# Turning the x chunks by VectorE and a DRAM round trip instead of by TensorE, in a state-space layer on one core

## The chip, the core and the metric

The kernel runs on one core of one Trainium2 chip. The metric is the device time of one execution in microseconds (us). The engines of the core are TensorE (PE in the profile; PEld is its weight load), VectorE (DVE), ScalarE (ACT), GpSimd (POOL) and SyncE (SP), which here only issues DMA transfers. Every engine works through its own list of instructions in order, and the lists are tied together by semaphores: an instruction may carry a wait until a counter has reached a value.

## What is computed

A state-space layer and a feed-forward layer, each behind a layer norm and with a residual. The input is 2 sequences of 512 tokens of 512 channels. The part that matters here, from the reference (heads H = 128 of P = 64 channels, G = 8 groups, state N = 128):

```
gate, xBC, dt = split(layernorm(input) @ in_proj_w.T)
x, B, C = split(silu(causal_conv(xBC) + conv_b))
dt = softplus(dt + dt_bias);  cum = cumsum(dt * A) inside a chunk
y  = (tril(C B^T * exp(cum_i - cum_j)) * dt_j) x        # inside a chunk
y += (C * exp(cum_i)) @ state_before                    # across chunks
state = exp(cum_last) * state_before + sum_j dt_j exp(cum_last - cum_j) B_j x_j
y += D * x
out = (rmsnorm_by_group(y * silu(gate)) * norm_w) @ out_w.T
```

After it a gated feed-forward layer with low-rank terms follows. Everything is fp32.

## The kernel before, in words

**Precision.** Most products split each fp32 operand into a high and a low part and take three TensorE products of them. The low parts are worked out by VectorE and GpSimd (`w_l`, `ow_l`, `xw_l`, `gT_l`, `b_tok_l`).

**Tiles and stages.** The 128 heads go in 8 groups of 16 heads (1024 channels of x, 8 tiles of 128). The tokens go in chunks of 128: four per sequence. A *unit* is one group of one sequence, so a group is two units or eight chunks, k = 0 to 7, and c = k % 4 is the place of a chunk in its unit; there are 64 chunks, numbered K = 8g + k. The kernel goes through one *slot* per chunk. While a unit's four chunks run, TensorE also projects the 18 tiles of the next unit: 5, 5, 5 and 3 in the four slots. A slot lasts 25.6 us, the fourth of a unit 17.0 us, a whole group 187.65 us.

**A slot on TensorE** (line numbers of the profile): `inside` (L1788, the product of the scores with x), `square_total` of the chunk before (L1862), `new_state` (from `xw_h`, `xw_l`), then the projections (`project`, L1712 to L1714, 12 products a tile), with the two `out_half` of the chunk before among them (L1846 high, L1836 low rows, L1829 low weights). Between projections stands `turn_x` (L1762): x comes from the convolution with channels on the partitions (`x_chr`), and the products need tokens there, so 8 transposes put the next chunk into the two PSUM banks `xt`. `match` (C B^T) and `across` follow.

**A slot on VectorE**: `add_skip` (D * x, L1436), `add_state` (L1475), `gated` (L1449), `scale_x` (L1404: `xdt` = turned x times dt, read from `xt`), `accumulate` (L1487: the output, waits for GpSimd's `rstd`), `scale_across` (L1425), `scores` (L1412, L1415), and the convolution's `taps` (L1385), three for each projected conv tile, which set the bank of that tile free: a projection waits for the bank of the second tile ahead of it. In the first slot of a group (k = 0) VectorE also makes `ow_l` (L1391) for the group's 8 output weight tiles and fades the state (L1458).

**GpSimd**: `xw` = `xdt` times the decay to the chunk's end (`weigh_x`, L725), `xw_l` (L733), `gT_l` (L738, waits for nothing but ScalarE), sums of squares (L744 to L748), `w_l` (L704), `rstd` (L753). In the fourth slot of a unit the order is `gT_l`, `xw`, the sums, `xw_l`.

**SyncE** issues all transfers of the loop in one queue, in the order of the program: in each slot four `decay` loads (L481) for the next chunk, two `ec` loads (L487), the weights `w_raw` (L455), and at the start of a unit `par`, `cols` and `cdec` (L472 to L476); around the start of a group also eight `ow_raw` (L469). The order is written out by hand in the loops.

Of the kernel before, what the change touches and what calls it, by code (L numbers as in the profile page):

```python
# [10 lines left out]
P = 128  # L11
# [21 lines left out]
PIECE = KT * P  # L33

# [90 lines left out]
def build(nc, x_in, wp_in, ow_in, wdt_in, par_in, dt_bias_in, a_log_in,  # L125
# [3 lines left out]
    cols_dram = nc.dram_tensor("cols_scratch", (GROUPS, BATCH, P, UNIT_COLS), F32, kind="Internal").ap()  # L129
    cdec_dram = nc.dram_tensor("cdec_scratch", (BATCH, GROUPS, GH * SC), F32, kind="Internal").ap()  # L130

    with ExitStack() as ctx:
# [41 lines left out]
        decay = sc("decay", [P, GH, P])  # L174
        ec = sc("ec", [P, CT, P])
# [7 lines left out]
        gT_h, gT_l = sc("gT_h", [P, CT, P], F32R), sc("gT_l", [P, CT, P], F32R)  # L183
# [142 lines left out]
        tx_done = sem("tx_done")  # L326
        mt_done = sem("mt_done")
# [123 lines left out]

        @block.sync
        def _(sp):
# [30 lines left out]
            def load_ec(g, k):  # L484
                for a in range(2):
                    src = ecum_dram[k, a].rearrange("(g n) t -> g (n t)", g=GROUPS)[g]
                    sp.dma_start(ec[a * HDIM:(a + 1) * HDIM, :, :].rearrange("p n t -> p (n t)"),  # L487
                                 src.unsqueeze(0).broadcast_to([HDIM, CT * P])).then_inc(ec_loaded, 16)

# [79 lines left out]
            for n in range(4):  # L569
                sp.wait_ge(cols_stored[n], 32 if n < 2 else 16)  # L570
            sp.wait_ge(rows_stored, 16 * BATCH)
# [46 lines left out]
            def body(g, last):  # L618
                for k in range(CHUNKS):
# [21 lines left out]
                    if more:  # L641
                        for q in range(QUARTERS):
                            sp.wait_ge(in_done, K * QUARTERS + q + 1)
                            load_decay(gn, kn, q)
                    if more and kn % SC > 0:
# [38 lines left out]
        def _(pool):  # L684
# [595 lines left out]
        def _(dve):  # L1280
# [113 lines left out]
            def scale_x(g, k):  # L1394
# [3 lines left out]
                dve.wait_ge(tx_done, K + 1)  # L1398
# [4 lines left out]
                for h in range(2):  # L1403
                    last = dve.tensor_tensor(per_head(xdt[:, half(h)]), per_head(xt[h][:, :]),  # L1404
                                             spread(cols[:, b, DT, c, h * 8:h * 8 + 8], HDIM), ALU.mult)
                last.then_inc(xdt_ready, 1)

# [778 lines left out]
```

## Time and profile before

| | |
|---|---|
| median of 3 runs | 1740.41 us (1739.31 to 1741.37) |
| span of the profiled execution, first to last instruction | 1737.2 us |
| what lies around the span, by the median | 3.2 us |
| mean granted TensorE clock | 0.999 of full speed |
| busy: PE, PEld, DVE, ACT, POOL | 1724.5, 1436.9, 1221.0, 1192.8, 1182.1 us |
| DMA queue of SyncE | 209.87 MB, 41.7% of 16 engines |

The profile has one execution. Busy time is that of instructions other than those that issue, branch or wait. The chain of waits goes back from the last instruction to whatever released it at each step. The device time reported for the profiled execution itself is not part of the profile; its span is 3.2 us below the median of the runs, and a span is turned into a time by adding that.

### The profile page before, as it was taken

What the parts mean: (1) busy time and instruction counts of PE and PEld (TensorE: products, weight loads), DVE (VectorE), ACT (ScalarE), POOL (GpSimd) and SP (SyncE); (2) the same over time, 40 slices, a digit from 0 to 9 for tenths busy, and PEclk for the clock granted to TensorE, in tenths of its full rate; (3) what the DMA queues carried; (4) which work ended last, traced back from release to release, by engine and by line L of the source; (5) the groups of instructions that cost most, each with busy time, mean ns of one, the idle gap of its engine ahead of it and who ended that gap; (6) DMA issues with size and microseconds to landing.
All of it is one profiled execution on the core that took longest, in us unless ns stands there. A gap on an engine that the chain in (4) does not pass through costs nothing.

```text
span 1737.2 us, 27735 instructions
## 1 busy us (share of the span) xinstructions
PE 1724.5 (99%) x9925; PEld 1436.9 (83%) x9925; DVE 1221.0 (70%) x2154; ACT 1192.8 (69%) x2232; POOL 1182.1 (68%) x1058
## 2 busy tenths in 40 slices
PE   9999999999999999999999999999999999999999
PEld 7788888888888888888888888888888888787887
DVE  8886778768785769676875878586867688663323
ACT  6887677767867677767776777768777777663421
POOL 5586768677777668676867687766867686774510
PEclk9999999999999999999999999999999999999999
DMA  5534435343543443443534354345343353444201
GB/s 192 171 107 116 125 116 169 109 119 105 162 128 114 121 146 112 121 116 112 174 115 115 97 162 128 114 122 151 114 118 113 110 174 101 118 114 134 80 15 49
DMA packets 122056, 211.63 MB, mean 122 GB/s; under 512 B 24256, under 2 KB 28992, under 8 KB 121920
## 3 DMA queue, kind: packets, MB, share of 16 engines
q1 hardware_dynamic: 121920, 209.87, 41.7%
q8 instruction: 80, 1.31, 0.3%
q14 instruction: 56, 0.46, 0.1%
HBM read 205.09 MB, written 4.72 MB: 121 GB/s over the span
## 4 chain that ended last, share of the span: by engine, by line
PE 97%; DVE 1%; DMA 1%; POOL 0%; ACT 0%; issue 0%; POOLq 0%
PE bank L1712 19%; PE bank L1714 18%; PE bank L1713 18%; PE bank L1788 7%; PE bank L1846 7%; PE bank L1836 7%; PE bank L1829 7%; PE bank L1803 5%; PE bank L1762 2%; PE bank L2091 1%; PE bank L2092 1%; PE bank L2093 1%; PE bank L1862 1%; PE bank L1772 1%; PE bank L1953 1%; DMA w_raw<-in_wp 0%
## 5 line engine op out<-in xcount | busy, mean ns | idle before, releaser
L704 POOL TENSOR_TENSOR w_l<-w_raw,w_h 128x512 fp32r<-128x512 f32 x288 | 379.6, 1321 | 341.2 <-ACT w_h L900 341.2
L1712 PE MATMUL bank<-x_h,w_h 128*128 128x512 f32 (+1 forms) x1328 | 527.0, 397 | 3.9 <-DVE x_ch L1385 2.3
L1714 PE MATMUL bank<-x_h,w_l 128*128 128x512 f32 (+1 forms) x1328 | 519.7, 391 | 0.0
L1713 PE MATMUL bank<-x_l,w_h 128*128 128x512 f32 (+1 forms) x1328 | 518.1, 390 | 0.0
L1385 DVE SCALAR_TENSOR_TENSOR x_ch<-bank,par,x_ch 128x511 f32<-128x511 f32 (+2 forms) x384 | 287.2, 749 | 80.3 <-ACT x_ch L918 71.2
L953 ACT ACTIVATE decay<-decay,cols 128x128 f32<-128x128 f32 x1024 | 318.2, 390 | 3.7 <-DMA cdec<-cdec_scratch 1.6
L1712 PEld LDWEIGHTS bank<-x_h,w_h 128*128 128x128 f32 (+1 forms) x1328 | 249.5, 188 | 55.1 <-issue 3.1
L1714 PEld LDWEIGHTS bank<-x_h,w_l 128*128 128x128 f32 (+1 forms) x1328 | 249.2, 188 | 54.6
L1713 PEld LDWEIGHTS bank<-x_l,w_h 128*128 128x128 f32 (+1 forms) x1328 | 249.7, 188 | 51.1
L1415 DVE TENSOR_TENSOR decay<-decay,bank 128x512 f32<-128x512 f32 x256 | 171.3, 683 | 107.1 <-ACT decay L953 107.1
L918 ACT ACTIVATE x_ch<-bank,par 128x512 f32<-128x512 f32 x128 | 99.0, 774 | 185.6 <-PE bank L1714 185.5
L710 POOL TENSOR_SCALAR_AFFINE_SELECT decay<-decay 128x512 f32<-128x512 f32 x256 | 173.9, 697 | 65.8 <-DMA decay<-cum_scratch 64.3
L1436 DVE SCALAR_TENSOR_TENSOR bank<-x_ch,par,bank 128x128 f32<-128x128 f32 x512 | 138.4, 350 | 92.8 <-PE bank L1788 92.8
L900 ACT ACTIVATE w_h<-w_raw 128x512 fp32r<-128x512 f32 x288 | 178.7, 621 | 4.4 <-DMA w_raw<-in_wp 4.4
L738 POOL TENSOR_TENSOR gT_l<-sgT,gT_h 128x1024 fp32r<-128x1024 f32 x64 | 153.9, 2405 | 8.2 <-ACT gT_h L972 8.2
L939 ACT ACTIVATE sgT<-bank 128x512 f32<-128x512 f32 x122 | 71.9, 590 | 111.9 <-PE bank L1714 111.7
L1846 PE MATMUL bank<-ow_h,gT_h 128*128 128x512 f32 x512 | 137.3, 390 | 0.0
L1836 PE MATMUL bank<-ow_h,gT_l 128*128 128x512 f32 x512 | 136.9, 389 | 0.0
L1829 PE MATMUL bank<-ow_l,gT_h 128*128 128x512 f32 x512 | 136.9, 389 | 0.0
L1788 PEld LDWEIGHTS bank<-decay,xdt 128*64 128x64 f32 x2048 | 110.5, 137 | 22.6 <-issue 22.6
L1788 PE MATMUL bank<-decay,xdt 128*64 128x128 f32 x2048 | 125.9, 276 | 0.0
L733 POOL TENSOR_TENSOR xw_l<-xw,xw_h 128x1024 fp32r<-128x1024 f32 x48 | 114.9, 2394 | 0.3 <-ACT xw_h L965 0.3
(161 smaller groups left out, 2760.0 us busy)
## 6 DMA issues: line engine op xcount, KB each, us to landing
w_raw<-in_wp SPq DMA_DIRECT2D x288, 256.0 KB, 3.0
decay<-cum_scratch SPq DMA_DIRECT2D x256, 256.0 KB, 4.1
ec<-ecum_scratch SPq DMA_DIRECT2D x96, 256.0 KB, 6.2
ow_raw<-in_ow SPq DMA_DIRECT2D x64, 256.0 KB, 4.8
w_raw<-in_w SPq DMA_DIRECT2D x48, 256.0 KB, 2.7
acc<-in_x SPq DMA_DIRECT2D x8, 256.0 KB, 4.5
out<-acc SPq DMA_DIRECT2D x8, 256.0 KB, 2.0
cols<-cols_scratch SPq DMA_DIRECT2D x16, 96.0 KB, 2.7
```

What stands on the lines that cost most here:

```text
L704: pool.tensor_tensor(w_l[:, s, :], w_raw[:, s, :], w_h[:, s, :].bitcast(F32), ALU.subtract).then_inc(wl_ready, 1)
L710: pool.affine_select(out=d, in_=d, compare_op=ALU.is_ge, fill=fill, base=0, pattern=[[0, QH], [1, P]], channel_multiplier=-1).then_inc(mas ...
L900: act.activation(w_h[:, s, :], w_raw[:, s, :], ACT.Copy).then_inc(wh_ready, 1)
L953: last = act.activation(decay[:, h, :], decay[:, h, :], ACT.Exp, bias=cols[:, b, CUM, c, h:h + 1], scale=-1.0)
L1385: dve.scalar_tensor_tensor(out=conv(bu, t)[:, s:], in0=bank_of(u, i)[:, 0:SEQ - s], scalar=w, in1=conv(bu, t)[:, s:], op0=ALU.mult, op1=AL ...
L1712: pe.matmul(dst, wh, xh, start=(opens and k == 0), stop=False)
L1713: pe.matmul(dst, wh, xl, start=False, stop=False)
L1714: last = pe.matmul(dst, wl, xh, start=False, stop=(k == len(terms) - 1 and not more))
L1788: last = pe.matmul(yb[n // 4][a * HDIM:(a + 1) * HDIM, tok(n % 4)], xdt[:, h * HDIM:(h + 1) * HDIM], decay[:, h, :], start=(c == 0), stop= ...
L1829: last = pe.matmul(ob[:, :], gT_h[:, n, :], ow_l[:, n, :], start=False, stop=(k == 0 and n == CT - 1))
L1836: last = pe.matmul(ob[:, :], gT_l[:, n, :], ow_h[:, n, :], start=False, stop=(k > 0 and n == CT - 1))
L1846: pe.matmul(ob[:, :], gT_h[:, n, :], ow_h[:, n, :], start=(n == 0), stop=False)
```

## The change

For 63 of the 64 chunks TensorE no longer turns x. VectorE turns it in blocks of 32 x 32 within SBUF (one instruction, 128 x 1024), SyncE stores the blocks with four transfers of 128 KB into a scratch in DRAM, each block at its turned place, and fetches the whole turned chunk (512 KB) into the SBUF tile `xw`. `scale_x` reads it from there instead of from PSUM. The first chunk (K = 0) is still turned by TensorE. VectorE's blocks lie in memory that is free at that time: that of `ec` for the second chunk of a unit, that of `gT_l` for the others; `gT_low` on GpSimd and `load_ec` on SyncE therefore wait until the store is done. `xw` shares memory with `xw_l`, so the fetch waits for the state product before. In the normal loop `accumulate` moves ahead of `scale_x`. Waits of TensorE on `xdt_ready` at other places become waits on `state_ready` or `x_l_ready`.

The chunk two ahead is turned in the first and the second slot of a unit; the first two chunks of the next unit are turned in its fourth slot. Each chunk is fetched in the slot ahead of its use, the slot in which `scale_x` reads it.

```diff
             def store_x(g, k):                      # SyncE
+                K = g * CHUNKS + k
+                sp.wait_ge(x_turned, K)
+                dst = xt_dram[K % 2].rearrange("(b t) (c f) -> c t b f", b=QUADS, c=QUADS)
+                for q in range(QUADS):
+                    sp.dma_start(dst[q], x_sq_of(k)[q * SQ:(q + 1) * SQ, :, :, :].rearrange("p b n t -> p b (n t)")
+                                 ).then_inc(x_stored[K % 2], 16)
+            def fetch_x(g, k):
+                K = g * CHUNKS + k
+                sp.wait_ge(x_stored[K % 2], stored_no(K))
+                sp.wait_ge(st_done, n_state(g, k))
+                sp.dma_start(xw[:, :], xt_dram[K % 2]).then_inc(x_fetched, 16)
...
                         load_decay(gn, kn, q)
+                    if c == 0:
+                        store_x(g, k + 2)
+                    if c == SC - 1:
+                        store_x(gn, kn)
+                    else:
+                        fetch_x(gn, kn)
+                    if c == 0:
+                        sp.wait_ge(x_stored[1], stored_no(K + 1))
...
+                    if c == 1:
+                        store_x(g, k + 2)
                     if not first:
                         load_next_w(g, last, b, tiles[0])
+                    if c == SC - 1:
+                        fetch_x(gn, kn)
+                        store_x(gn, kn + 1)
...
             def gT_low(g, k):                       # GpSimd
                 pool.wait_ge(gTh_ready, K + 1)
+                if c < 2:
+                    pool.wait_ge(x_stored[K % 2], stored_no(K + 2))
+                elif c == SC - 1 and K < GROUPS * CHUNKS - 1:
+                    pool.wait_ge(x_stored[0], stored_no(K + 1))
...
             def scale_x(g, k):                      # VectorE
-                dve.wait_ge(tx_done, K + 1)
+                if some(K):
+                    dve.wait_ge(x_fetched, 16 * K)
+                else:
+                    dve.wait_ge(tx_done, 1)
...
+                for a in range(2):
+                    by = dts[:, a, :].unsqueeze(2).unsqueeze(3).broadcast_to([P, CT, QUADS // 2, SQ])
+                    last = dve.tensor_tensor(xd[:, a, :, :, :], xs[:, a, :, :, :], by, ALU.mult)
+            def turn_x(g, k, K0):
+                if c < 2:
+                    dve.wait_ge(silu_done, conv_no(2 * g + b, CONV_TILES))
+                if c == 1:
+                    if some(K - 1):
+                        dve.wait_ge(z_scaled, n_across(g, k))
+                elif some(K0):
+                    dve.wait_ge(out_done, 2 * K0)
+                dve.transpose(x_sq_of(k).rearrange("p b n t -> p n b t"), x_ch[:, b, :, tok(c)]).then_inc(x_turned, 1)
...
+                    if c == 0:
+                        turn_x(g, k + 2, g * CHUNKS + k)
+                    if c == SC - 1:
+                        turn_x(gn, kn, g * CHUNKS + k)
                     add_skip(g, k)
...
                         gated(g, k)
+                    if c == 1:
+                        turn_x(g, k + 2, g * CHUNKS + k)
+                    if c == SC - 1:
+                        turn_x(gn, kn + 1, g * CHUNKS + k)
...
-                    scale_x(gn, kn)
                     if not first:
                         accumulate(*before)
+                    scale_x(gn, kn)
...
-                        turn_x(gn, kn)              # TensorE, the same in the last unit
                         match(gn, kn)
```

VectorE in the last slot of a group, from the scores to the next scores, before:

```order
L1415 TENSOR_TENSOR decay<-decay,bank 128x512 [waits exp_ready]
L1436 SCALAR_TENSOR_TENSOR bank<-x_ch,par,bank 128x128 [waits in_done]
L1436 SCALAR_TENSOR_TENSOR bank<-x_ch,par,bank 128x128 x3
L1436 SCALAR_TENSOR_TENSOR bank<-x_ch,par,bank 128x128 [waits in_done]
L1436 SCALAR_TENSOR_TENSOR bank<-x_ch,par,bank 128x128 x3
L1481 TENSOR_SCALAR mean_sq<-bank 128x1 [waits ss_done]
L1449 TENSOR_TENSOR sgT<-bank,sgT 128x4x128 [waits y_ready]
L1449 TENSOR_TENSOR sgT<-bank,sgT 128x4x128
L1404 TENSOR_TENSOR xdt<-bank,cols 128x512 [waits in_done,tx_done,unit_loaded0]
L1404 TENSOR_TENSOR xdt<-bank,cols 128x512
L1487 SCALAR_TENSOR_TENSOR acc<-bank,rstd,acc 128x512 [waits rstd_ready,out_done]
```

and after (`gT_sq` and `ec_sq` are the turned blocks of the next unit's first and second chunk):

```order
L1497 TENSOR_TENSOR decay<-decay,bank 128x512 [waits exp_ready]
L1488 STREAM_TRANSPOSE gT_sq<-x_ch 128x8x4x32 [waits out_done,silu_done]
L1518 SCALAR_TENSOR_TENSOR bank<-x_ch,par,bank 128x128 [waits in_done]
L1518 SCALAR_TENSOR_TENSOR bank<-x_ch,par,bank 128x128 x3
L1518 SCALAR_TENSOR_TENSOR bank<-x_ch,par,bank 128x128 [waits in_done]
L1518 SCALAR_TENSOR_TENSOR bank<-x_ch,par,bank 128x128 x3
L1563 TENSOR_SCALAR mean_sq<-bank 128x1 [waits ss_done]
L1531 TENSOR_TENSOR sgT<-bank,sgT 128x4x128 [waits y_ready]
L1531 TENSOR_TENSOR sgT<-bank,sgT 128x4x128
L1488 STREAM_TRANSPOSE ec_sq<-x_ch 128x8x4x32 [waits z_scaled,silu_done]
L1569 SCALAR_TENSOR_TENSOR acc<-bank,rstd,acc 128x512 [waits rstd_ready,out_done]
L1475 TENSOR_TENSOR xdt<-xw,cols 128x8x64 [waits in_done,x_fetched,unit_loaded0]
```

Two turns have come in, ahead of `add_skip` and behind `gated`, the scaling stands behind the accumulation, and it waits for the fetch (`x_fetched`) where it waited for TensorE's transposes (`tx_done`).

VectorE in the slot after it, the first of the next group, from `gated` to the taps, before:

```order
L1449 TENSOR_TENSOR sgT<-bank,sgT 128x4x128 [waits y_ready,gate_done]
L1449 TENSOR_TENSOR sgT<-bank,sgT 128x4x128
L1391 SCALAR_TENSOR_TENSOR ow_l<-ow_raw,par,ow_h 128x512 [waits owh_ready] x2
L1404 TENSOR_TENSOR xdt<-bank,cols 128x512 [waits xw_ready,in_done,tx_done]
L1404 TENSOR_TENSOR xdt<-bank,cols 128x512
L1487 SCALAR_TENSOR_TENSOR acc<-bank,rstd,acc 128x512 [waits rstd_ready,out_done]
L1391 SCALAR_TENSOR_TENSOR ow_l<-ow_raw,par,ow_h 128x512 [waits owh_ready] x4
L1458 TENSOR_TENSOR state<-state,cdec 128x1024 [waits state_ready,z_done]
L1385 SCALAR_TENSOR_TENSOR bcT<-bank,par,bcT 128x511 [waits tap0_ready]
```

and after:

```order
L1531 TENSOR_TENSOR sgT<-bank,sgT 128x4x128 [waits y_ready,gate_done]
L1531 TENSOR_TENSOR sgT<-bank,sgT 128x4x128
L1449 SCALAR_TENSOR_TENSOR ow_l<-ow_raw,par,ow_h 128x512 [waits owh_ready] x2
L1569 SCALAR_TENSOR_TENSOR acc<-bank,rstd,acc 128x512 [waits rstd_ready,out_done]
L1475 TENSOR_TENSOR xdt<-xw,cols 128x8x64 [waits xw_ready,in_done,x_fetched]
L1475 TENSOR_TENSOR xdt<-xw,cols 128x8x64
L1449 SCALAR_TENSOR_TENSOR ow_l<-ow_raw,par,ow_h 128x512 [waits owh_ready] x4
L1540 TENSOR_TENSOR state<-state,cdec 128x1024 [waits state_ready,z_done]
L1443 SCALAR_TENSOR_TENSOR bcT<-bank,par,bcT 128x511 [waits tap0_ready]
```

The scaling with its wait for the fetch now stands between the accumulation and the four `ow_l`, the fade and the taps.

SyncE in these two slots, before:

```order
L455 DMA w_raw<-in_wp 128x512 [waits pj_done] x3
L469 DMA ow_raw<-in_ow 128x512 [waits out_done]
L469 DMA ow_raw<-in_ow 128x512 x3
L472 DMA par<-in_par 128x66 [waits g_ready]
L475 DMA cols<-cols_scratch 128x192
L476 DMA cdec<-cdec_scratch 128x64
L455 DMA w_raw<-in_wp 128x512 [waits pj_done]
L469 DMA ow_raw<-in_ow 128x512 [waits out_done]
L469 DMA ow_raw<-in_ow 128x512
L481 DMA decay<-cum_scratch 128x512 [waits in_done] x4
L487 DMA ec<-ecum_scratch 64x1024 [waits z_scaled]
```

and after, the last slot of the group first:

```order
L498 DMA decay<-cum_scratch 128x512 [waits in_done] x4
L513 DMA xt_scratch<-gT_sq 32x4x256 [waits x_turned]
L513 DMA xt_scratch<-gT_sq 32x4x256 x3
L472 DMA w_raw<-in_wp 128x512 [waits pj_done] x2
L521 DMA xw<-xt_scratch 128x1024 [waits st_done,x_stored0]
L513 DMA xt_scratch<-ec_sq 32x4x256 [waits x_turned]
L513 DMA xt_scratch<-ec_sq 32x4x256 x3
L472 DMA w_raw<-in_wp 128x512 [waits pj_done]
L486 DMA ow_raw<-in_ow 128x512 [waits out_done]
```

then the first slot of the next group:

```order
L472 DMA w_raw<-in_wp 128x512 [waits pj_done]
L486 DMA ow_raw<-in_ow 128x512 [waits out_done]
L486 DMA ow_raw<-in_ow 128x512
L498 DMA decay<-cum_scratch 128x512 [waits in_done] x4
L513 DMA xt_scratch<-gT_sq 32x4x256 [waits x_turned]
L513 DMA xt_scratch<-gT_sq 32x4x256 x3
L521 DMA xw<-xt_scratch 128x1024 [waits st_done,x_stored1]
L504 DMA ec<-ecum_scratch 64x1024 [waits z_scaled,x_stored1]
L504 DMA ec<-ecum_scratch 64x1024
L472 DMA w_raw<-in_wp 128x512 [waits pj_done]
```

Two stores and a fetch have come in among the three weight loads of the one slot, and four stores and a fetch between the `decay` and the `ec` loads of the other, behind the loads of `ow_raw`, `par`, `cols`, `cdec` and `w_raw`.

## Rows read from the trace of the kernel before

**Rows 1.** The page, sections 1 and 4: busy time by engine; chain that ended last.

```profile
PE 1724.5 (99%) x9925; PEld 1436.9 (83%) x9925; DVE 1221.0 (70%) x2154; ACT 1192.8 (69%) x2232; POOL 1182.1 (68%) x1058
...
PE 97%; DVE 1%; DMA 1%; POOL 0%; ACT 0%; issue 0%; POOLq 0%
```

**Rows 2.** Timeline, TensorE: start us, us, line, tile, idle before; one turn.

```profile
909.56 0.40 PE L1714 MATMUL bank<-x_h,w_l 128*128 128x512 f32 x1
909.79 0.80 PE L1762 MATMUL bank<-ident_r,x_chr 128*128 128x128 f32 x8
910.42 0.25 PE L1771 MATMUL bank<-ident_r,bcTr 128*128 128x128 f32 x1
```

**Rows 3.** Line 1458, the fade: count, shortest, median and longest ns.

```profile
L1458 DVE TENSOR_TENSOR state<-state,cdec x32: 1214/1307/2922, 95.0 to 1546.3; 128x1024 f32<-128x1024 f32 x32
```

**Rows 4.** Timeline, slot 998.63 to 1015.65 (fourth of a unit): ScalarE, SyncE, VectorE, GpSimd, TensorE.

```profile
997.81 1.91 ACT L926 ACTIVATE x_ch<-x_ch 128x2048 f32<-128x2048 f32 x1
...
999.33 1.75 SPq L481 DMA_DIRECT2D decay<-cum_scratch  x4
...
1004.52 1.29 DVE L1404 TENSOR_TENSOR xdt<-bank,cols 128x512 f32<-128x512 f32 x2 [1.26 <-issue]
...
1007.99 2.41 POOL L738 TENSOR_TENSOR gT_l<-sgT,gT_h 128x1024 fp32r<-128x1024 f32 x1
...
1010.34 1.92 POOL L725 TENSOR_TENSOR xw<-xdt,cols 128x1024 f32<-128x1024 f32 x1
...
1014.84 2.37 POOL L733 TENSOR_TENSOR xw_l<-xw,xw_h 128x1024 fp32r<-128x1024 f32 x1
...
1017.80 0.48 PE L1712 MATMUL bank<-xw_h,b_tok_h 128*128 128x512 f32 x1
```

**Rows 5.** Timeline, slot 1015.65 to 1041.26 (first of a group): VectorE, then TensorE.

```profile
1025.30 0.75 DVE L1487 SCALAR_TENSOR_TENSOR acc<-bank,rstd,acc 128x512 f32<-128x512 f32 x1 [0.76 <-POOL rstd L753]
...
1025.96 5.28 DVE L1391 SCALAR_TENSOR_TENSOR ow_l<-ow_raw,par,ow_h 128x512 fp32r<-128x512 f32 x4
...
1031.16 1.65 DVE L1458 TENSOR_TENSOR state<-state,cdec 128x1024 f32<-128x1024 f32 x1
...
1032.74 2.31 DVE L1385 SCALAR_TENSOR_TENSOR bcT<-bank,par,bcT 128x511 f32<-128x511 f32 x3
...
1015.65 1.97 PE L1788 MATMUL bank<-decay,xdt 128*64 128x128 f32 x32
...
1035.73 0.39 PE L1712 MATMUL bank<-x_h,w_h 128*128 128x512 f32 x1
```

**Rows 6.** Timeline of SyncE's issues in the same slot.

```profile
1013.04 2.23 SPq L469 DMA_DIRECT2D ow_raw<-in_ow  x4
...
1018.17 1.99 SPq L481 DMA_DIRECT2D decay<-cum_scratch  x4
...
1020.20 1.12 SPq L487 DMA_DIRECT2D ec<-ecum_scratch  x2
```

**Rows 7.** DMA, 998.6:1015.6, then 1016.7:1024 with its total: count, KB each, us to landing.

```profile
decay<-cum_scratch SPq DMA_DIRECT2D x4, 256.0 KB, 3.7
...
DMA packets 1557, 2.21 MB, mean 303 GB/s; under 512 B 430, under 2 KB 558, under 8 KB 1557
...
decay<-cum_scratch SPq DMA_DIRECT2D x4, 256.0 KB, 6.3
```

**Rows 8.** Windows early in the run: busy by engine, PEclk, DMA share, GB/s.

```profile
58.00:60.00 2.00, 0.67 (x3) 0.61 (x4) 1.93 (x4) 2.00 (x7) 0.50 (x1) 1.00 0.77 254
60.00:62.00 2.00, 2.00 (x7) 1.59 (x6) 1.96 (x3) 2.00 (x7) 0.94 (x2) 0.54 0.26 57
62.00:64.00 2.00, 2.00 (x8) 1.54 (x8) 1.91 (x4) 2.00 (x6) 1.13 (x1) 0.60 0.66 201
```

**Rows 9.** Timeline, the first chunk: VectorE's scaling, TensorE's first use.

```profile
80.00 1.29 DVE L1404 TENSOR_TENSOR xdt<-bank,cols 128x512 f32<-128x512 f32 x2 [2.92 <-PE bank L1762]
...
82.67 0.55 PE L1788 MATMUL bank<-decay,xdt 128*64 128x128 f32 x6
```

More of the change, by code:

```diff
@@ L182, in build @@
         y_r = sc("y_r", [P, CT, P], F32R)
[L183 removed]
+        gT_h = sc("gT_h", [P, CT, P], F32R)
+        gT_sq = under("gT_sq", [P, QUADS, CT, SQ])
+        gT_l = sc("gT_l", [P, CT, P], F32R)
         b_tok_h, b_tok_l = sc("b_tok_h", [P, P], F32R), sc("b_tok_l", [P, P], F32R)
@@ L326, in build @@
         tx_done = sem("tx_done")
+        x_turned = sem("x_turned")
+        x_stored = [sem(f"x_stored{n}") for n in range(2)]
+        x_fetched = sem("x_fetched")
         mt_done = sem("mt_done")
@@ L450, in next_chunk, with x_sq_of, stored_no @@
             return not last, g + 1, 0
+        def x_sq_of(k):
+            return ec_sq if k % SC == 1 else gT_sq
+        def stored_no(K):
+            return 16 * QUADS * ((K + 1) // 2)
         @block.sync
@@ L1402, in scale_x @@
                         dve.wait_ge(xw_ready, n_state(*((g, k) if k else (g - 1, CHUNKS))))
-                for h in range(2):
-                    last = dve.tensor_tensor(per_head(xdt[:, half(h)]), per_head(xt[h][:, :]),
-                                             spread(cols[:, b, DT, c, h * 8:h * 8 + 8], HDIM), ALU.mult)
-                last.then_inc(xdt_ready, 1)
+                if not some(K):
+                    for h in range(2):
+                        last = dve.tensor_tensor(per_head(xdt[:, half(h)]), per_head(xt[h][:, :]),
+                                                 spread(cols[:, b, DT, c, h * 8:h * 8 + 8], HDIM), ALU.mult)
+                    last.then_inc(xdt_ready, 1)
+                    return
+                xs = xw.rearrange("p (a s n t) -> p a n s t", a=2, s=QUADS // 2, n=CT)
+                xd = xdt.rearrange("p (n a s t) -> p a n s t", n=CT, a=2, s=QUADS // 2)
+                dts = cols[:, b, DT, c, :].rearrange("p (n a) -> p a n", a=2)
+                for a in range(2):
+                    by = dts[:, a, :].unsqueeze(2).unsqueeze(3).broadcast_to([P, CT, QUADS // 2, SQ])
+                    last = dve.tensor_tensor(xd[:, a, :, :, :], xs[:, a, :, :, :], by, ALU.mult)
+                last.then_inc(xdt_ready, 1)
+            def turn_x(g, k, K0):
+                K, b, c = g * CHUNKS + k, k // SC, k % SC
+                if c < 2:
[6 more added lines that the diff above has]
+                dve.transpose(x_sq_of(k).rearrange("p b n t -> p n b t"), x_ch[:, b, :, tok(c)]).then_inc(x_turned, 1)
             def scores(g, k, q):
@@ L1720, in norm_transpose @@
                     pe.wait_ge(x_l_ready, c - 3)
-                if k == 1 and c in (2, SC, SC + 1):
-                    pe.wait_ge(xdt_ready, (GROUPS - 1) * CHUNKS + (SC if c == 2 else c + 2) + 1)
+                if k == 1 and c == 2:
+                    pe.wait_ge(x_l_ready, CHUNKS + 1)
+                if k == 1 and c in (SC, SC + 1):
+                    pe.wait_ge(state_ready, n_state(GROUPS - 1, c + 2))
                 if k == 1 and c == SC - 1:
@@ L1813, in new_state @@
                 pe.wait_ge(xw_l_ready, n_state(g, k) + 1)
-                pe.wait_ge(xdt_ready, K + 1)
+                if some(n_state(g, k)):
+                    pe.wait_ge(state_ready, n_state(g, k))
+                else:
+                    pe.wait_ge(xdt_ready, 1)
                 if g == GROUPS - 1 and k in (SC, CHUNKS - 2):
```

39 lines of the change are left out of this document (23 added, 16 removed).

## The prediction

> **What bounds the kernel now.** I began with the page's busy times and its chain of waits. TensorE is busy 99% of the span and holds 97% of the chain, while VectorE, the next, is busy 70% [rows 1]. So the time is TensorE's list of work plus the few places where it stands still, and an edit is worth what it takes out of that list, less what it makes TensorE wait. Next I read the timeline of TensorE around one turn, for what is taken out. Then I laid all engines beside one another in the two slots in which the new path is longest, the fourth of a unit and the first of a group, to see by how much each result is early. Last came the DMA rows, because the turned x now travels over the queue that carries everything else. A slot's time is given below as us from its start (998.63 for the fourth, 1015.65 for the first).
>
> **What is removed.** The last product ahead of a turn starts at 909.56, the eight transposes at 909.79 and what follows at 910.42: one turn takes 0.63 us of TensorE [rows 2]. 63 are taken away: 63 x 0.63 = 39.7 us. Nothing on TensorE takes their place, so this is sure as long as TensorE doesn't wait. It also empties 2 PSUM banks, which nothing uses.
>
> **What is added on VectorE.** A turn of 128 x 1024 within SBUF isn't in the trace. The nearest row is the fade, also 128 x 1024 in SBUF: 1.21 us at its shortest, 1.31 in the median, 2.92 at its longest [rows 3]. I take 1.2, since a turn reads one operand and the fade two; its bounds are 1.2 and 2.9. For the scaling from SBUF in place of PSUM I take 1.4, by the fade's median; it was 1.29 [rows 4]. 63 turns are some 76 us on an engine with 516 us to spare, and where VectorE isn't late they cost nothing; the cover is its idle time. What counts is when the scaled x comes.
>
> **The fourth slot of a unit, 14 times.** Before, the scaling started at 5.9 and ended at 7.2. GpSimd used it only at 11.7, after `gT_l`, because it was early; from `xw` (1010.34) to the end of `xw_l` (1014.84 + 2.37) it takes 6.87 us, ends at 18.6, and TensorE's state product starts at 19.2 [rows 4]. The slack is 0.6. Now the convolution's last step ends at 1.1, the turn at about 2.4, SyncE is through with its four decay loads at 2.45 [rows 4] and issues four store pieces in about 2 us, by the four decay issues [rows 6], to 4.4. The store has no row. A decay load of the same slot lands 3.7 us after its issue [rows 7], which puts the store's end at 8.1. The fetch waits for that, goes out at 8.2 and lands by the same row at 11.4 to 11.9; I take 11.4, since the loads ahead of it have drained by then. Bounds: 9.5, each leg a us shorter, and 12.5. The scaling ends at 12.8, and `xw_l` 6.87 later, at 19.7. TensorE, 0.63 earlier without its turn, wants it at 18.5: a stall of 1.2 us, with bounds of 0.1 (the fetch at 10.3 or so) and 2.5. This falls into the slot that follows. Seven of the 14 go into a fifth chunk (k = 4), in whose slot nothing else is tight: 7 x 1.2 = 8.4 us.
>
> **The first slot of a group, 7 times.** Here the queue is full. Between SyncE's issue of `ow_raw` at 1013.04 and the `ec` loads the transfers move at a mean of 303 GB/s, and a decay load takes 6.3 us to land in place of 3.7 [rows 7]. The last decay load is issued at 4.5 [rows 6], so it lands at 10.8. Behind it now come 512 KB of store and 512 KB of fetch, 1.05 MB: 3.5 us at 303 GB/s. The fetch would land at 14.3. Bounds: 12.5, if the store doesn't slow the fetch (10.8 + 1.7), and 15.3, if small pieces cost it a us more. I take 14.0, between their middle of 13.9 and the 14.3. VectorE is ready for the scaling when the accumulation is done, 10.4 before [rows 5] and about 11.2 with the stall of 1.2 ahead of it. So it sits idle until 14.0. Then comes what is queued behind it: the scaling 1.4, the four `ow_l` 5.20 (1025.96 to 1031.16), the fade 1.58 (to 1032.74), and three taps 2.31 [rows 5]: done at 24.5. Those taps free the PSUM bank that TensorE's tile at 1035.73 uses [rows 5]. It gets there at 20.1 - 0.63 + 1.2 = 20.7. The stall is 3.8; before, the taps were done 0.7 us ahead of it (1035.05 against 1035.73). With the 1.2 at the slot's start one group loses 5.0 us, bounds 2.1 (the fetch in time, but the scaling, the added turn and the stall of 1.2 still ahead of the taps) and 7. Seven times: 35 us. The slots of a group's fifth chunk have no `ow_l` and no such row of taps, and I count nothing there; those of the third chunks likewise.
>
> **The other waits.** `gT_l` in the second slot now waits for the store of a chunk two ahead. GpSimd's `w_l` and `xw` stand behind it, and TensorE's low output rows want it. By the same 3.7 us it is ready within a us of the need: I take 0.2 in 15 slots, 3 us (0 to 13). In the first slot `load_ec` waits for a store issued a slot earlier: nothing. The head: before, scaling (80.00) led into scores and into TensorE's first use at 82.67 without slack [rows 9]. A turn now comes between, 1.2; four store issues come ahead of the decay loads, 2.0 by the decay issues [rows 6]; and the first fetch has no cover, about 1.3. That makes 4.5, bounds 3 and 7. In the last unit two slots have VectorE as late as in the slot of [rows 5]: 1.5, bounds 0 and 4.
>
> **The clock.** The granted clock is 0.999 over the span. Early in the run, though, TensorE was busy for 0.67 of 2 us and the clock of the next 2 us was 0.54, that is mostly its lower level of 1.2 GHz [rows 8]. In the 2 us behind them it was 0.60 [rows 8]. Together they lost 2 x 0.46 + 2 x 0.40 = 1.7 us. Stalls of 3.8 us may do this seven times (12 us) or not at all; I take half, 6 us.
>
> **The sum.** -39.7 + 35 + 8.4 + 3 + 4.5 + 1.5 + 6 = +18.7 us on the span of 1737.2: 1755.9. The median of the runs lies 3.2 above the span, so the time is 1759 us.
>
> **A rule that speaks against the change.** The fade's shortest and longest time differ by 1.7 us [rows 3]: something holds it up when it meets other work. The Trainium skill (SBUF — State Buffer, "Who interferes with whom") says that a VectorE instruction with two SBUF inputs and a GpSimd instruction that reads SBUF exclude one another, and that the later one blocks fully. The fade's row agrees with it but doesn't show who held it. The scaling now has two inputs in SBUF, as the fade. By that rule the time would be that of the second rival below; by the fade's median it stays with the sum above.
>
> **Rivals.** *First, the fetch is in time (faster).* The queue drains sooner than I think, or the store's pieces run beside the loads, so VectorE never waits for the fetch in a group's first slot. Then only 2.1 a group is left there: 7 x 2.1 = 15; the fourth slots cost 0.1 x 7 = 1, the head 3, the rest 1: -39.7 + 20 = -20, span 1717.5, time 1720 to 1721. For it: over the whole span the queue takes 41.7% of the DMA engines (the table), and in the fourth slot decay loads land in 3.7 us [rows 7]. Against it: the 303 GB/s of just that stretch. It decides at a landing of 11.2 in the first slot; gain and losses are even at 11.3, or at 12.2 without the clock's term. If the VectorE work is covered too, 1706 is the end. *Second, the scaling is held up by GpSimd.* GpSimd's `gT_l` takes 2.41 us [rows 4]. If each of the 14 scalings on the two tight paths waits for two thirds of such an instruction, 1.6 us, 22 us are added, less 2 where it waits anyway: 1779. For it the fade's longest row; against it, its median near its shortest: most fades met nothing. *Third, the store is slow.* It writes 2048 small pieces, for which the trace has no row. If both legs together take 3 us more, all 14 paths are 3 us later: 42 us more, 1801. Against it only that the kernel's other DRAM round trips don't stop TensorE. *Fourth,* losses and gain cancel: within 0.2%, 3.5 us, which is about what a measurement of this kernel can tell from no change.
>
> **Chances.** Forecast 0.49 (1759; its own range 1745 to 1778 from the bounds of 12.5 and 15.3 and of the clock), first rival 0.28, second 0.10, third 0.08, fourth 0.05. Faster 0.28, same 0.05, slower 0.67. The range 1712 to 1788 leaves out the third rival and the ends of the others.
>
> **What would show it.** Right: no L1762 but the first chunk's; in each first slot of a group VectorE idle ahead of the scaling, released by a DMA, for about 3 us, and TensorE idle ahead of its fifth tile by nearly 4, released by the taps; TensorE idle 1.2 us at the state product of the first and fifth chunks, released by `xw_l`; a turn near 1.2 us. Wrong: the fetch landing before 11.2 us of the slot, or VectorE through with the four `ow_l` before TensorE needs their bank; and a turn above 2 us would add to both paths.

## The result: 5% slower, and the profile after

| | before | after |
|---|---|---|
| median | 1739.86 us (4 runs, 1739.26 to 1741.37) | 1824.13 us (4 runs, 1816.21 to 1829.30) |
| ratio | | 1.0484 (95% interval 1.0455 to 1.0512) |
| span of the profiled execution | 1737.2 us | 1814.4 us |
| mean granted TensorE clock | 0.999 | 0.991 |

The forecast was 1759 us, between 1712 and 1788: the sign was right, the size not. Of 77 us more in the span it had 19.

The page after, busy times and the chain that ended last:

```profile
PE 1710.8 (94%) x9421; PEld 1399.6 (77%) x9421; DVE 1369.7 (75%) x2217; ACT 1197.9 (66%) x2232; POOL 1226.1 (68%) x1058
...
PE 32%; DVE 27%; DMA 13%; issue 8%; ACT 8%; POOL 6%; SPq 4%; DVEq 0%; POOLq 0%; ACTq 0%
```

TensorE was 99% busy and 97% of the chain [rows 1]; now its share of the chain is 32%, and most of the rest goes through VectorE and the transfers (8% is `issue`, time for which the profile shows no wait). The list of its waits (what was waited for, us in total, times, longest) has grown from some 10 us to 100:

```profile
PE bank L1806 <- DVE bcT L1443: 19.9, 5, 4.0
PE bank L1806 <- issue: 15.8, 16, 1.2
PE bank L1860 <- DVE mean_sq L1563: 11.6, 14, 1.2
PE bank L1877 <- DVE decay L1497: 11.1, 13, 2.1
PE bank L1806 <- POOL w_l L758: 10.7, 3, 4.6
PE bank L1928 <- POOL gT_l L796: 9.6, 8, 3.3
PE bank L1921 <- DVE ow_l L1449: 8.9, 6, 3.4
```

The second line, `issue`, is the state product at the start of the first and fifth slots: the profile names no releaser, but GpSimd's `xw_l` ends 0.1 us before it in the slot shown below.

Where it goes is seen from the length of the slots (from one start of `inside` on TensorE to the next; means over the groups, us):

| run | first of a group (k = 0, 7 slots) | fifth (k = 4, 7) | fourth of a unit (14) | third of a unit |
|---|---|---|---|---|
| before | 25.60 | 25.7 | 17.0 | 25.6 |
| after | 34.24 | 27.1 | 17.4 | 25.0 |
| no transfers, scaling from PSUM | 25.38 | 25.1 | 16.3 | 24.9 |
| no transfers, scaling from SBUF | 31.32 | 25.2 | 17.3 | 25.0 |
| whole change, dt in PSUM | 31.34 | 28.2 | 16.4 | 24.9 |
| the same, only first chunks by DRAM | 27.94 | 28.3 | 16.4 | 25.6 |
| the same, all but first chunks by DRAM | 32.92 | 25.2 | 17.0 | 24.9 |

The groups' first slots alone cost 7 x 8.6 = 60 us more. One of them after, from 1256.79 to 1291.85. VectorE (start us, us, line, idle before; the first line is from the fourth slot ahead of it):

```profile
1253.06 1.29 DVE L1475 TENSOR_TENSOR xdt<-xw,cols 128x512 f32<-128x512 f32 x2 [4.57 <-DMA xw<-xt_scratch]
...
1268.80 0.75 DVE L1569 SCALAR_TENSOR_TENSOR acc<-bank,rstd,acc 128x512 f32<-128x512 f32 x1 [1.95 <-POOL rstd L811]
1272.47 1.73 DVE L1475 TENSOR_TENSOR xdt<-xw,cols 128x512 f32<-128x512 f32 x2 [2.91 <-DMA xw<-xt_scratch]
1274.12 6.16 DVE L1449 SCALAR_TENSOR_TENSOR ow_l<-ow_raw,par,ow_h 128x512 fp32r<-128x512 f32 x4
1280.20 2.28 DVE L1540 TENSOR_TENSOR state<-state,cdec 128x1024 f32<-128x1024 f32 x1
1282.41 2.31 DVE L1443 SCALAR_TENSOR_TENSOR bcT<-bank,par,bcT 128x511 f32<-128x511 f32 x3
```

and TensorE's idle times in it, with the issue of the fetch on SyncE:

```profile
1259.37 0.66 PE L1877 MATMUL bank<-decay,xdt 128*64 128x128 f32 x8 [1.05 <-DVE decay L1497]
...
1261.34 0.47 PE L1806 MATMUL bank<-xw_h,b_tok_h 128*128 128x512 f32 x1 [1.00 <-issue]
...
1276.32 1.20 PE L1921 MATMUL bank<-ow_l,gT_h 128*128 128x512 f32 x4 [1.24 <-DVE ow_l L1449]
...
1284.86 0.76 PE L1806 MATMUL bank<-x_h,w_h 128*128 128x512 f32 x1 [4.62 <-POOL w_l L758]
```

```profile
1264.41 0.70 SPq L521 DMA_DIRECT2D xw<-xt_scratch  x1
```

The fetch goes out at 7.6 us of the slot and has landed at 15.7, the latest of the seven (12.9 to 15.7, 14.4 in the mean). VectorE sits idle 2.91 for it. Then the scaling, the four `ow_l` (6.16, where [rows 5] have 5.28) and the fade (2.28 against 1.65) are all slower than before, the taps end at 27.9, and TensorE has been idle four times, 7.9 us in all. The last of these, 4.62, ended with a `w_l` of GpSimd, 0.1 us behind the taps. The scaling and the turn (count, shortest, median and longest ns of one):

```profile
L1475 DVE TENSOR_TENSOR xdt<-xw,cols x126: 676/958/2896, 98.3 to 1635.1; 128x512 f32<-128x512 f32 x126
```

```profile
L1488 DVE STREAM_TRANSPOSE gT_sq<-x_ch x47: 1211/1237/1249, 84.0 to 1600.2; 128x1024 f32<-128x1024 f32 x47
```

One half of the scaling took 684 ns each time from PSUM. It now takes 676 to 2896 ns, 1229 in the mean (149.9 us in 126 instructions). The turn takes 1.24 us wherever it stands.

### The profile page after: what moved, and what is told of

It reads as the page before. It is cut to its first block, busy times and chain, and to the rows that moved or that the text cites. A ratio compares the mean times of both kernels' runs of the same rounds, so it can differ in the third digit from the quotient of the medians.

```text
span 1814.4 us, 27197 instructions
## 1 busy us (share of the span) xinstructions
PE 1710.8 (94%) x9421; PEld 1399.6 (77%) x9421; DVE 1369.7 (75%) x2217; ACT 1197.9 (66%) x2232; POOL 1226.1 (68%) x1058
## 4 chain that ended last, share of the span: by engine, by line
PE 32%; DVE 27%; DMA 13%; issue 8%; ACT 8%; POOL 6%; SPq 4%; DVEq 0%; POOLq 0%; ACTq 0%
PE bank L1806 6%; DVE x_ch L1443 6%; PE bank L1808 6%; PE bank L1807 6%; DMA xw<-xt_scratch 6%; DMA xt_scratch<-gT_sq 6%; DVE xdt L1475 4%; DVE ow_l L1449 4%; DVE decay L1497 3%; SPq L513 3%; ACT x_ch L984 3%; POOL xw L779 2%; PE bank L1877 2%; DVE gT_sq L1488 2%; PE bank L1928 2%
## 5 line engine op out<-in xcount | busy, mean ns | idle before, releaser
L758 POOL TENSOR_TENSOR w_l<-w_raw,w_h 128x512 fp32r<-128x512 f32 x288 | 408.6, 1421 | 315.6 <-ACT w_h L958 310.1
L1806 PE MATMUL bank<-x_h,w_h 128*128 128x512 f32 (+1 forms) x1328 | 533.0, 401 | 34.9 <-DVE bcT L1443 19.9
L1443 DVE SCALAR_TENSOR_TENSOR x_ch<-bank,par,x_ch 128x511 f32<-128x511 f32 (+2 forms) x384 | 286.1, 746 | 26.3 <-ACT x_ch L976 17.1
L1497 DVE TENSOR_TENSOR decay<-decay,bank 128x512 f32<-128x512 f32 x256 | 167.3, 680 | 68.4 <-ACT decay L1011 68.0
L1475 DVE TENSOR_TENSOR xdt<-xw,cols 128x512 f32<-128x512 f32 x126 | 149.9, 1229 | 84.1 <-DMA xw<-xt_scratch 79.3
L796 POOL TENSOR_TENSOR gT_l<-sgT,gT_h 128x1024 fp32r<-128x1024 f32 x64 | 163.4, 2554 | 67.4 <-DMA xt_scratch<-gT_sq 62.1
L764 POOL TENSOR_SCALAR_AFFINE_SELECT decay<-decay 128x512 f32<-128x512 f32 x256 | 173.3, 701 | 29.1 <-DMA decay<-cum_scratch 28.8
```

What stands on the lines that cost most here:

```text
L758: pool.tensor_tensor(w_l[:, s, :], w_raw[:, s, :], w_h[:, s, :].bitcast(F32), ALU.subtract).then_inc(wl_ready, 1)
L764: pool.affine_select(out=d, in_=d, compare_op=ALU.is_ge, fill=fill, base=0, pattern=[[0, QH], [1, P]], channel_multiplier=-1).then_inc(mas ...
L1443: dve.scalar_tensor_tensor(out=conv(bu, t)[:, s:], in0=bank_of(u, i)[:, 0:SEQ - s], scalar=w, in1=conv(bu, t)[:, s:], op0=ALU.mult, op1=AL ...
L1475: last = dve.tensor_tensor(xd[:, a, :, :, :], xs[:, a, :, :, :], by, ALU.mult)
L1497: dve.tensor_tensor(d, d, cbb[:, 0:P].unsqueeze(1).broadcast_to([P, QH, P]), ALU.mult).then_inc(s_ready, 1)
L1806: pe.matmul(dst, wh, xh, start=(opens and k == 0), stop=False)
```

## The experiments

Each ratio is against seven executions of the kernel before (median 1738.40 us), with its 95% interval. Distances from the change are from its 1824.13 us.

**Turns without transfers.** The stores and the fetch are left out, and the scaling reads PSUM, so it gets other values than x:

```diff
-                for q in range(QUADS):
-                    sp.dma_start(dst[q], ...).then_inc(x_stored[K % 2], 16)
...
-                sp.dma_start(xw[:, :], xt_dram[K % 2]).then_inc(x_fetched, 16)
...
+                    last = dve.tensor_tensor(per_head(xdt[:, half(h)]), per_head(xt[h][:, :]), ...)
```

> The changed kernel without its stores and fetches: VectorE still makes its 63 turns and TensorE none, but the scaling reads what lies in the two PSUM banks, which is not the turned x. Three theories for the 84 us: the queue (the store and the fetch make everything in SyncE's queue late), the port (the scaling with two SBUF inputs and GpSimd hold each other up), the turns (VectorE has no room for 63 of them). Queue and port: the gain without the losses, 1740 - 40 + 0 to 8 = 1700 to 1708. Turns: 1740 or more.

Measured: 1707.08 us, ratio 0.9823 (0.9795 to 0.9852). The 40 us of [rows 2] are there, less some 8 (1738.40 - 1707.08 = 31). Third and fourth slots are 0.70 us shorter, the first of a group only 0.23. So the 63 turns on VectorE, with the accumulation moved ahead, cost TensorE no more than those 8 us.

**The scaling from SBUF, still without transfers.** Against the run before, one operand (the tile read is not x either):

```diff
-                xs = xw.rearrange("p (a s n t) -> p a n s t", ...)
+                xs = xw_l.bitcast(F32).rearrange("p (a s n t) -> p a n s t", ...)
```

> As the run before, but the scaling reads an SBUF tile (xw_l) in place of PSUM; still no store and no fetch, so its values are not x. Queue: within 6 us of the run with PSUM. Port: 30 us or more above it.

Measured: 1771.57, ratio 1.0194 (1.0163 to 1.0224). Reading the operand from SBUF costs 64 us by itself. What it looks like, in the fourth slot of a unit: VectorE's two halves, and GpSimd's `gT_l` beside them.

```profile
1215.50 3.78 DVE L1469 TENSOR_TENSOR xdt<-xw_l,cols 128x512 f32<-128x512 f32 x2
```

```profile
1215.89 2.83 POOL L790 TENSOR_TENSOR gT_l<-sgT,gT_h 128x1024 fp32r<-128x1024 f32 x1
```

The two halves end at 1219.28, 0.56 us after `gT_l` (1218.72): together they took 3.78 us where PSUM took 1.29 [rows 4]. In the changed kernel itself, in the fourth slot ahead of the one above, the fetch was so late that `gT_l` was over, and two halves took 1.29 (1253.06). In its third slots they meet `gT_l` as here:

```profile
1224.94 3.77 DVE L1475 TENSOR_TENSOR xdt<-xw,cols 128x512 f32<-128x512 f32 x2
```

```profile
1225.33 2.84 POOL L796 TENSOR_TENSOR gT_l<-sgT,gT_h 128x1024 fp32r<-128x1024 f32 x1
```

By slots, two halves take 3.8 us there, 3.7 in the fifth, 2.2 in the first, 1.6 in the second and 1.3 in the fourth. The Trainium skill (SBUF — State Buffer, "Who interferes with whom") has a read port that VectorE's second SBUF input shares with GpSimd, under an exclusive lock; these rows agree, as the second half ends only when `gT_l` is over, and the longest half took 2.90 us.

**Transfers alone.** The kernel before, with stores and fetches of the same sizes at the same places:

```diff
+                for q in range(4):
+                    sp.dma_start(dst[q], src).then_inc(x_stored[K % 2], 16)
...
+                sp.dma_start(xt_back[K % 2], xt_dram[K % 2]).then_inc(x_fetched, 16)
```

> The kernel before, with TensorE's turns, and the same stores (4 x 128 KB in pieces of 1 KB) and fetches (512 KB) at the same places of SyncE's queue, but from weights in DRAM to scratch in DRAM, so that nobody but SyncE waits for them. Queue: 25 to 60 us above the kernel before, in the first slots of the groups. Port and turns: within 5 us of it.

Measured: 1739.72, ratio 1.0003 (0.9992 to 1.0015). A miss for the queue theory: 66 MB more in SyncE's queue delay nothing that is needed. (They go from DRAM to DRAM, so the side in SBUF isn't in it.) What is left of the theory is who waits for them.

**The second chunk of a group back on TensorE.** `via` names the chunks that go by VectorE and DRAM (the edit is cut to it):

```diff
+        def via(K):
+            k = K % CHUNKS
+            return K > 0 and K < GROUPS * CHUNKS and (k != 1)
```

In this run and in all that follow with a `via`, a chunk that TensorE turns is scaled from PSUM and ahead of the accumulation, as in the kernel before.

> The changed kernel, but the second chunk of each group (the one scaled in the group's first slot) is turned by TensorE again and is neither stored nor fetched. The first slots of the groups cost 60 us more than before. If the late fetch of that chunk makes this: 50 us of it go, 1765 to 1775. If it is the store of the third chunk in the same slot or the two stores of the slot ahead that fill the queue: less than 25 us go, 1795 or more.

Measured: 1766.53, ratio 1.0165 (1.0136 to 1.0195). 58 of the 84 us hang on the chunk that is scaled in the first slot, by either theory, since there the port and the late fetch fall together.

**dt in PSUM.** The whole change, with its factors in PSUM:

```diff
+                dve.tensor_copy(xt[0][:, 0:GH], cols[:, b, DT, c, :]).then_inc(dt_copied, 1)
+                dve.wait_ge(dt_copied, K)
...
-                dts = cols[:, b, DT, c, :].rearrange("p (n a) -> p a n", a=2)
+                dts = xt[0][:, 0:GH].rearrange("p (n a) -> p a n", a=2)
```

> The whole change, but the factors dt of a chunk (128 x 16) are first copied into a PSUM bank that is free then, so that the scaling has one input in SBUF (the fetched x) and one in PSUM. Port: the 64 us that two SBUF inputs cost without transfers go again or nearly so, 1755 to 1770, and a scaling half takes 0.68 us at each occurrence. If it isn't the port but the mere reading of x from SBUF, or if the late fetch had hidden the port already: 1800 or more.

Measured: 1789.78, ratio 1.0286 (1.0244 to 1.0328), 34 us below the change, between the two expectations. The scaling (count, shortest, median, longest ns) doesn't vary any more:

```profile
L1478 DVE TENSOR_TENSOR xdt<-xw,bank x126: 679/685/689, 99.1 to 1601.3; 128x512 f32<-128x512 f32 x126
```

So the port is worth 64 us where nothing else is late and some 34 in the changed kernel, where late fetches move the scalings of the fourth slots past `gT_l`, and `gT_l` itself waits for stores in the second. The fourth slots are back at 16.4.

> As the run before, and the second chunk of each group is turned by TensorE again, neither stored nor fetched. Queue: what the first slots of the groups still lose by the late fetch (3 us each in the changed kernel above the run without transfers) goes, 20 to 30 us below the run before, 1730 to 1745. If the two store blocks and the fourth slots make the rest: within 10 us of the run before.

(dt in PSUM, `via` as in the fourth experiment.) Measured: 1764.92, ratio 1.0149 (1.0128 to 1.0169): 25 us below the run before, as the difference was expected; but that run came out higher, and what is left stands in the first and the fifth slots alike (28.8 each): it is the first chunk's round trip, not the second's fetch.

> dt in PSUM, and only the third and fourth chunks of each unit go by VectorE and DRAM, the first two are turned by TensorE. 32 turns less on TensorE are 20 us. If late fetches for the first two chunks make all that is left of the loss: 1719 to 1725, faster than both kernels. If storing and fetching 512 KB in a slot costs by itself: 1735 or more.

(`via`: K % 4 >= 2.) Measured: 1736.60, ratio 0.9987 (0.9977 to 0.9996). A miss for the first case: some of the expected gain is missing (compare the fourth chunks alone, below), and the second case holds, 1735 or more. GpSimd's `gT_l` waits 60 us in all for stores, where with the fourth chunks alone it waits 23; the first slots last 26.3, and the second ones 25.8, though a turn of 0.7 us is gone from them.

> dt in PSUM, all chunks by VectorE and DRAM, and in the first slots of the units SyncE issues the fetch ahead of the store of the chunk after next, not behind it. Queue: the fetch lands 2 to 3.5 us earlier there, a stall of the first slots shrinks by as much: 10 to 25 us below the run with the fetch behind. If the fetch isn't what is late there: within 5 us of it.

(The lines of the fetch and of the store at c = 0 change places.) Measured: 1789.73, the same as without. The fetch does land 2 us earlier in the groups' first slots (12.0 in the mean, it was 14.3), and they are 1.1 us shorter (30.2), but the store is later by as much (14.1, it was 12.1). In the fifth slots the store is 4.5 us later, the fetch only 0.3 earlier, and they are 1.1 us longer (29.3). TensorE's longest wait for `gT_l` is 6.4 us, where it was 4.9.

**Fourth chunks only, and more.** `via`: K % 4 == 3; then k in (3, 6, 7).

> dt in PSUM, and only the fourth chunk of each unit goes by VectorE and DRAM (turned and stored in the unit's second slot, fetched and scaled in its third). The third slots lasted 24.91 us in place of 25.61 in the runs before. If nothing else is touched: 16 x 0.7 = 11 us below the kernel before, 1728 to 1731. If the wait of gT_l for the store in the second slot costs as much: 1736 or more.

> As the run before, and the third chunk of each group's second unit goes that way too (stored in the fifth slot of a group, where no output weights are loaded). 8 turns less, 5 us, less what gT_l waits for the store: 1724 to 1730.

Measured: 1726.83, ratio 0.9932 (0.9919 to 0.9944), and 1725.52, 0.9925 (0.9910 to 0.9939). The third slots last 24.91 and the others what they did before.

**First chunks only** (`via`: K % 4 == 0).

> dt in PSUM, and only the first chunk of each unit goes by VectorE and DRAM, where the turn, the store, the fetch and the scaling all fall in one slot of 17 us. If this round trip is the main cost that is left without the port: 15 first slots of 2 to 3 us each and a clock that falls in some of them, 1760 to 1775. If the queue in the first slots of the groups is: within 8 us of the kernel before.

Measured: 1764.37, ratio 1.0148 (1.0130 to 1.0167). Its waits of TensorE:

```profile
PE bank L1827 <- issue: 14.8, 15, 1.0
PE bank L1909 <- DVE decay L1515: 13.6, 14, 2.2
```

1.0 us in each of 15 slots ahead of the state product (`issue`, that is `xw_l` again), as forecast; and as much in 14 slots for the last quarter of the scores, which wasn't: VectorE's scores stand behind the scaling. The fetch lands at 11.4 to 13.4 us of the fourth slots, 12.3 in the mean.

**The accumulation behind the scaling**, as before the change, all else changed:

```diff
-                    if not first:
-                        accumulate(*before)
                     scale_x(gn, kn)
+                    if not first:
+                        accumulate(*before)
```

> The whole change, but the accumulation stays behind the scaling, as in the kernel before. Since the fetch comes last in the first slots, the accumulation then waits for it: 0 to 10 us above the changed kernel. If the accumulation ahead is what puts the scaling beside GpSimd's gT_l (both start behind rstd): 10 to 30 us below it.

Measured: 1889.43, ratio 1.0867 (1.0848 to 1.0887), 65 us above the change. A miss by size: TensorE's next output product waits for the accumulation, which now waits for the fetch. The cost is in the fourth slots (22.6 us in place of 17.4), and the mean clock falls to 0.965.

```profile
PE bank L1938 <- DVE acc L1569: 64.7, 24, 5.0
```

**All but the first chunks** (`via`: K % 4 > 0, dt in PSUM).

> dt in PSUM, all chunks by VectorE and DRAM but the first of each unit, which TensorE turns. If the losses add up: the run with all chunks (1790) less what the first chunks alone cost above the kernel before (25 us), 1760 to 1768. If the first chunk's delay is hidden behind the late fetch of the second: 1780 or more.

Measured: 1780.43, ratio 1.0241 (1.0220 to 1.0261): the losses don't add up; the late fetch alone costs nearly as much. One first slot shows the forecast's mechanism undisturbed. VectorE, then TensorE and the clock (the column behind the busy times, ahead of the DMA share), slot start 1041.99:

```profile
1055.39 1.29 DVE L1491 TENSOR_TENSOR xdt<-xw,bank 128x512 f32<-128x512 f32 x2
1056.60 4.53 DVE L1463 SCALAR_TENSOR_TENSOR ow_l<-ow_raw,par,ow_h 128x512 fp32r<-128x512 f32 x4
1061.05 2.92 DVE L1558 TENSOR_TENSOR state<-state,cdec 128x1024 f32<-128x1024 f32 x1
1063.90 2.31 DVE L1457 SCALAR_TENSOR_TENSOR bcT<-bank,par,bcT 128x511 f32<-128x511 f32 x3
```

```profile
1066.35 0.76 PE L1827 MATMUL bank<-x_h,w_h 128*128 128x512 f32 x1 [4.00 <-DVE bcT L1457]
```

```profile
1062.00:1066.00 4.00, 0.35 (x2) 0.00 (x0) 3.93 (x4) 3.08 (x7) 3.84 (x4) 0.87 0.21 66
1066.00:1070.00 4.00, 3.65 (x9) 2.91 (x10) 4.00 (x5) 1.51 (x5) 4.00 (x3) 0.50 0.00 0
1070.00:1074.00 4.00, 4.00 (x15) 3.21 (x14) 4.00 (x7) 0.00 (x0) 2.15 (x2) 0.77 0.01 4
```

The fetch lands at 13.2, the taps end at 24.2, TensorE is idle 4.0. Then the clock is at half for 4 us and at 0.77 for 4 more: 2.0 + 0.9 us on top. In this run it falls in the second half of all seven first slots (31.8 to 34.3 us each): in four behind the stall ahead of the fifth tile, in three already behind a wait of 2.0 to 3.4 us for `ow_l`. In the changed kernel it falls behind the fifth tile's stall in all seven. With both delays and dt in PSUM the picture is another. Three windows of a first slot that starts at 462.88 and takes 30.05 us:

```profile
466.88:468.88 2.00, 1.84 (x5) 1.54 (x6) 1.32 (x6) 2.00 (x5) 2.00 (x3) 0.63 0.78 243
468.88:470.88 2.00, 2.00 (x6) 1.52 (x5) 1.24 (x3) 1.27 (x3) 0.55 (x1) 0.51 1.05 363
486.88:488.88 2.00, 1.61 (x7) 1.38 (x8) 2.00 (x4) 2.00 (x6) 1.84 (x3) 1.00 0.48 131
```

There the clock falls at the slot's start, behind the first chunk's stall, as in six of the seven; at the end it is up, and in five of the seven slots nothing falls there any more. That fits two delays that together cost less than the sum: TensorE comes later to its fifth tile, and the stall there is gone in three of the seven and 1.3 to 4.6 us in the others.

**Fifth slots too** (`via`: k in (3, 5, 6, 7), dt in PSUM).

> dt in PSUM; the fourth chunk of each unit, and the second and third of each group's second unit. 32 turns less. If a fetch in the fifth slot of a group is in time, since no output weights are loaded there: 1720 to 1724. If the store in the slot ahead or gT_l's wait costs more than 0.63 a slot: 1728 or more.

Measured: 1721.75, ratio 0.9910 (0.9891 to 0.9930), faster than both kernels, if by less than 1%: half the turns go by VectorE, and the fifth slots, where no output weights are loaded, last 24.91.

**Scaling ahead of `rstd`**: without transfers, from SBUF, the accumulation behind.

> Without stores and fetches, scaling from an SBUF tile (not x), as in the run that took 1771.6 us, but the accumulation behind the scaling. Then the scaling starts ahead of rstd and so ahead of gT_l. If being beside gT_l is what holds it: 25 us or more below that run, 1710 to 1745. If any GpSimd work holds it as much: within 10 us of it.

Measured: 1723.91, ratio 0.9916 (0.9896 to 0.9935), 48 us below the same with the accumulation ahead. VectorE and GpSimd in the first slot of a group:

```profile
1197.54 2.38 DVE L1469 TENSOR_TENSOR xdt<-xw_l,cols 128x512 f32<-128x512 f32 x2
1200.44 0.75 DVE L1563 SCALAR_TENSOR_TENSOR acc<-bank,rstd,acc 128x512 f32<-128x512 f32 x1 [0.52 <-POOL rstd L805]
```

```profile
1200.31 2.41 POOL L790 TENSOR_TENSOR gT_l<-sgT,gT_h 128x1024 fp32r<-128x1024 f32 x1
```

The scaling is over (1199.92) when `gT_l` begins. With the accumulation ahead it starts right behind `rstd`, on which GpSimd's `decay` and `gT_l` follow: the order that spares TensorE a wait for the fetch is the one that puts the scaling beside `gT_l`.

## Why the prediction was wrong

**The step that failed** is a term of the sum: "For the scaling from SBUF in place of PSUM I take 1.4, by the fade's median." It is 2.46 in the mean, and 3.66 without the transfers: the scaling stands beside GpSimd's `gT_l`, and a row that met little was taken for its price. Of the 65 us between the forecast and the result, some 34 go when dt is put in PSUM. The other 31 are in the terms below. The largest in the run with dt in PSUM: the clock, some 23 us by its mean of 0.986, where 6 stood, and TensorE's wait for the scores, 16.9 us, where nothing stood. The fade's longest row (2.92) stood there [rows 3] and was put into a rival with a chance of 0.10. That rival was sized wrong too: it counted 14 scalings at 22 us, where the port takes 34 here and 64 alone. It left out that the scaling of the third slots also meets `gT_l` and makes VectorE late in the fourth (17.3 in place of 16.3 us). And it priced a mean wait, where the place of the scaling, right behind `rstd`, makes it meet `gT_l` as a rule.

**The gain** (39.7) came to 31 with the turns on VectorE: 1707 us without the other losses. The **turns** themselves were right (1.24 us measured, 1.2 taken), and their cover held but for these 8 us at most, whose cause was not separated.

**First slots.** The mechanism was right: VectorE idle ahead of the scaling, released by a DMA, then `ow_l`, the fade, the taps, and TensorE idle until they end. Where the first chunk isn't in the way the sizes agree in the slot shown: landing 13.2 (14.0 forecast, 12.5 to 15.3; 14.2 in the mean of the seven), taps done at 24.2 (24.5), stall 4.0 (3.8). What the forecast left out there is TensorE's wait for `ow_l`, which stands behind the scaling too: 0.5 to 3.4 us in each, 12.8 in all. In the changed kernel the slot shown had the landing at 15.7 and 7.9 us of idle time, the forecast had 5.0: the fade and `ow_l` take longer as well, and two stalls ended with GpSimd's `w_l` (4.62 in the slot shown). The `w_raw` of that `w_l` had landed 5 us before ScalarE took it, behind its work on the late `xw`, so the queue is not what held it: the transfers alone cost nothing. (A store is 512 pieces of 1 KB, not the 2048 of the third rival: the packets of 512 B to 2 KB grew by 32256, which is 63 times 512.)

**Fourth slots.** The stall of 1.2 ahead of the state product came to 1.0. The sum missed a second one ahead of it, some 1.0 a slot for the scores where only the first chunks go that way: VectorE's own work behind the scaling was followed in the first slot and not here. And the fetch that both wait for was later than taken: it landed at 12.3 to 14.6 us, 13.3 in the mean, where 11.4 stood with a bound of 12.5. It went out at 8.3 as forecast (8.2), but took 4.9 us, where 3.2 had been taken by a decay load, which has half its size.

**The clock.** Taken at 6 us with 12 as its bound. By its mean, 0.991 x 1814 against 0.999 x 1737, it is some 14 us in the profiled execution: through the seven first slots it fell eight times, seven times for 1.7 us and once for twice that, 15.3 in all; the size of one fall was right ([rows 8] gave 1.7), the number was taken as half of seven. The profiled execution has the shortest time of the four; the others took 6 to 13 us longer at mean clocks of 0.980 to 0.983, by which the clock costs 29 to 35 us there.

**The head** lost 7 us (26.86 against 19.91 in the first slot), at the upper bound. **`gT_l`'s wait** was put at 3 us; TensorE waits 9.6 for it, of which 3.5 in the second slots that were meant, 3.3 in the very first slot (part of the head's 7) and 2.8 in the last unit. **The range** (1712 to 1788) left out the third rival, whose 1801 was the nearest of all; its mechanism, a slow store, isn't what made it: a store piece lands in 3.7 us in the median, as taken.

**What stays open.** Little of the 34 us that the port costs in the changed kernel can be the clock: by the mean clocks, its four executions lost 16 to 37 us, 29 in the mean, and the four with dt in PSUM 25 to 29, 27 in the mean (an estimate, since a low clock costs nothing while TensorE stands idle). Why the clock falls behind a pair of short stalls in some slots and not in others was not found.

## What to carry to other kernels

When an operand moves from PSUM to SBUF, look up what GpSimd does at that very time: a VectorE instruction with two SBUF inputs is priced by its longest row, not by its median, and one small operand put into PSUM takes that away. An in-order engine's wait costs what stands behind it, on each engine that reads its results; and here each stall of about 4 us ahead of the fifth tile was followed by a fall of the clock that cost another 1.7 us or more. Moving work off the bounding engine pays where the way round has room at every step: with dt in PSUM half of these turns, in slots with room, gain 0.9%, while all of them lose 2.9% (4.8% without it).

## What had not been expected of the hardware

- A 512 KB store and a 512 KB fetch in each slot, 66 MB in all, cost nothing as traffic (ratio 1.0003, from DRAM to DRAM), in a stretch in which 303 GB/s already moved [rows 7].
- The same VectorE instruction takes 676 to 2896 ns by what GpSimd does beside it, and 679 to 689 when one of its inputs is in PSUM, also beside `gT_l`.
- Each fall of TensorE's clock costs the same, 1.7 us, or twice that where it lasts twice as long; in the first slots of the changed kernel it came behind stalls of 4 to 5 us, once also behind stalls of 2.1 and 1.0. With dt in PSUM it came behind pairs of stalls, 0.6 to 2.3 us and then mostly 1.0, about 1 us apart, in nine of the 14 first and fifth slots; with only the first chunks by DRAM such pairs were followed by a fall in two of 14.
